# Two-layer decoder, first layer: the attention output chain in the scores' banks, and four pieces of TensorE work in another order

### What is the reference?

```python
# first block: RWKV
xr, xk, xv, xg = (x + xx * m for m in mixes)
r, k, v, g = xr @ W_r.T, xk @ W_k.T, xv @ W_v.T, sigmoid(xg @ W_g.T)
state = state * w + k[..., :, None] * v[..., None, :]      # per token
out = einsum('bhij,bhj->bhi', state, r)
y = (out * g) @ W_o.T
x = layernorm(x + layernorm(y) * gamma + beta)
# second block: cross attention, 16 heads of 64
q, K, V = x @ Wq.T, ctx @ Wk.T, ctx @ Wv.T
weights = softmax(q K^T / 8 + mask + causal)
x = layernorm(x + (weights @ V).reshape(...) @ Wo.T + bo)
# third block: experts
probs = softmax(x @ router_w.T); gate = top 4 of probs
x = layernorm(x + shared(x) + sum_r gate_r * (gelu(x @ up_r.T) @ down_r.T))
```

### What was edited?

The output chain of sequence 0 takes the bank (0 or 2) that the scores will need two heads later (`free`), begins at head 10 instead of 22 and is spread over the loop; three of the four turnings of sequence 1's outputs are done in the loop too, two of them behind the last scores. `rowproj(0, "y")` stands ahead of the last mix, mask rows and turned attention input ahead of the values of sequence 1, and the first two pairs of scores among sequence 1's queries, of which the last two pairs take the banks 6 and 7. The orders of ACT and DVE follow. The residual of sequence 0 is split into its sum (`added`) and its statistics.

```diff
@@ -56,7 +56,9 @@
 FAR = 3e38
 MID = P // 2
 UNITS = [(s, h) for s in range(NS) for h in range(AH)]
-OUT0 = AH + 6
+TURN0 = {4 * i + 10: 2 * i for i in range(AM // 2)}
+PROJ0, BACK0, ROUTE0 = AH + 8, AH + 14, AH + 16
+TURN1 = {AH + 10: 0, AH + 18: 2, AH + 20: 4}
 UPS = 16.0
 SBLK = 3 * P
 
@@ -520,23 +522,23 @@
                                                   src[:, t, k * P:k * P + P], ident[:, :])
                 ins.then_inc(*pe.up((key, s)))
 
-            def colproj(s, key, w, src, srcmark, m0, m1, ring=None):
+            def colproj(s, key, w, src, srcmark, m0, m1, ring=None, b=None):
 
                 for mark in srcmark:
                     eng.wait_ge(*pe.at(*mark))
                 for m in range(m0, m1, 2):
-                    o = take((key, s, m), (key, s, m, "out"), spot(RINGS[ring]) if ring else None)
+                    o = take((key, s, m), (key, s, m, "out"), spot(RINGS[ring]) if ring else b)
                     for j in range(2):
                         ins = group(o[:, j * T:j * T + T],
                                     [(w[:, k, (m + j) * P:(m + j) * P + P], src[:, k, :]) for k in range(KC)])
                     ins.then_inc(*pe.up((key, s, m)))
 
-            def colproj3(s, key, w, src, srcmark, m1):
+            def colproj3(s, key, w, src, srcmark, m1, m0=0, b=None):
 
                 for mark in srcmark:
                     eng.wait_ge(*pe.at(*mark))
-                for m in range(0, m1, 2):
-                    o = take((key, s, m), (key, s, m, "out"))
+                for m in range(m0, m1, 2):
+                    o = take((key, s, m), (key, s, m, "out"), b)
                     for j in range(2):
                         ins = group(o[:, j * T:j * T + T],
                                     [(w[:, k * AM + m + j, a_, :], src[:, b_, k, :])
@@ -622,6 +624,13 @@
                                      kq[:, t, m * P + 32 * j:m * P + 32 * j + 32], at[:, c0:c0 + P],
                                      start=False, stop=(m == KC - 1 and t == TT - 1 and q == 1))
                 ins.then_inc(*pe.up(("attn", s) if m == KC - 1 else ("mixed", s)))
+
+            def mask_bias(s):
+                o = take(("biasp", s), ("bias", s))
+                eng.wait_ge(*pe.at("mrow", s))
+                mm(o[:, 0:P], onesb[:, :], mrowb(s)[:, 0:P], start=True, stop=True)
+                ins = mm(o[:, P:SBLK], onesb[:, :], mrowb(s)[:, :], start=True, stop=True)
+                ins.then_inc(*pe.up(("biasp", s)))
 
             def attn_scores(n, s, m):
 
@@ -760,50 +769,60 @@
                 for u in range(len(RUNITS) + 2):
                     if u < len(RUNITS):
                         rwkv_scores(u)
+                    if u == len(RUNITS) + 1:
+                        rowproj(0, "y", wo, carve_r(0)["ag"], [("ag", 0)])
                     if u >= 3 and u % 2:
                         rwkv_mix(*RUNITS[u - 3][0:2])
-                for s in range(NS):
-                    rowproj(s, "y", wo, carve_r(s)["ag"], [("ag", s)])
+                rowproj(1, "y", wo, carve_r(1)["ag"], [("ag", 1)])
                 pe.stage("attn")
+
+                def queries(s, m0, m1, b=None):
+                    if g == 0:
+                        colproj(s, "Q", wq, zT[s], [("zT1", s, "out")], m0, m1, b=b)
+                    else:
+                        colproj3(s, "Q", wqh, z1h[s], [("zT1", s, "out"), ("halfq",)], m1, m0, b)
 
                 for s in range(NS):
                     if g == 0:
                         eng.wait_ge(*pe.at("rest"))
                         colproj(s, "K", wkk, cT[s], [("cT", s)], 0, AM)
+                    else:
+                        colproj3(s, "K", wkh, cTh[s], [("cTl", s), ("halfk",)], AM)
+                    if s == NS - 1:
+                        for s_ in range(NS):
+                            mask_bias(s_)
+                        for s_ in range(NS):
+                            transposes(s_, "zT1", z[s_], ("z1", s_))
+                    if g == 0:
                         val_whole(s)
                     else:
-                        colproj3(s, "K", wkh, cTh[s], [("cTl", s), ("halfk",)], AM)
                         eng.wait_ge(*pe.at("halfv"))
                         val_proj(s)
-                for s in range(NS):
-                    o = take(("biasp", s), ("bias", s))
-                    eng.wait_ge(*pe.at("mrow", s))
-                    mm(o[:, 0:P], onesb[:, :], mrowb(s)[:, 0:P], start=True, stop=True)
-                    ins = mm(o[:, P:SBLK], onesb[:, :], mrowb(s)[:, :], start=True, stop=True)
-                    ins.then_inc(*pe.up(("biasp", s)))
-                for s in range(NS):
-                    transposes(s, "zT1", z[s], ("z1", s))
-                for s in range(NS):
-                    if g == 0:
-                        colproj(s, "Q", wq, zT[s], [("zT1", s, "out")], 0, AM)
-                    else:
-                        colproj3(s, "Q", wqh, z1h[s], [("zT1", s, "out"), ("halfq",)], AM)
+                queries(0, 0, AM)
+                queries(1, 0, 4)
+                attn_scores(0, 0, 0)
+                queries(1, 4, 6, 6)
+                attn_scores(2, 0, 1)
+                queries(1, 6, 8, 7)
                 for n in range(len(UNITS) + 5):
-                    if n < len(UNITS) and n % 2 == 0:
+                    free = (n + 2 - n % 2) % 4
+                    if n in TURN0:
+                        turn_out(0, TURN0[n], free)
+                    if n in TURN1:
+                        turn_out(1, TURN1[n], free)
+                    if n == PROJ0:
+                        out_proj(0, free)
+                    if n == BACK0:
+                        transposes(0, "zT2", z2[0], ("z2", 0), free)
+                    if n == ROUTE0:
+                        router(0, free)
+                    if 2 < n < len(UNITS) and n % 2 == 0:
                         attn_scores(n, UNITS[n][0], UNITS[n][1] // 2)
                     if 0 <= n - 3 < len(UNITS):
                         attn_turn(n - 3, *UNITS[n - 3])
                     if 0 <= n - 5 < len(UNITS):
                         attn_values(n - 5, *UNITS[n - 5])
 
-                    if OUT0 <= n < OUT0 + AM // 2:
-                        turn_out(0, 2 * (n - OUT0), 4 + n % 2)
-                    if n == OUT0 + AM // 2:
-                        out_proj(0, 4 + n % 2)
-                    if n == OUT0 + 7:
-                        transposes(0, "zT2", z2[0], ("z2", 0), 4 + n % 2)
-                    if n == OUT0 + 9:
-                        router(0, 4 + n % 2)
                 eng.wait_ge(*pe.at("halves"))
                 pe.stage("moe")
                 for s in range(NS):
@@ -815,7 +834,7 @@
 
                         if s == 0:
                             if e == 0:
-                                for m in range(0, AM, 2):
+                                for m in range(6, AM, 2):
                                     turn_out(1, m)
                             if e == 2:
                                 out_proj(1)
@@ -1156,6 +1175,11 @@
                     if s == 0:
                         for s_ in range(NS):
                             ln_rstd(s_, "ln_1", TT)
+                    for s_ in range(NS) if s == NS - 1 else ():
+                        if g == 0:
+                            evict(("zT1", s_), flat(zT[s_]))
+                        else:
+                            evict(("zT1", s_), z1h[s_][:, 0].rearrange("p k t -> p (k t)"), outmark=("zT1h", s_))
                     for t in range(TT):
                         for j in range(2):
                             eng.wait_ge(*act.at("Vp", s, t, j))
@@ -1165,28 +1189,29 @@
                               scale=1.0 / ups).then_inc(
                                 *act.up(("Vp", s, t, j, "out")))
                     act.mark(("V", s, "out"))
-                for s in range(NS):
-                    if g == 0:
-                        evict(("zT1", s), flat(zT[s]))
-                    else:
-                        evict(("zT1", s), z1h[s][:, 0].rearrange("p k t -> p (k t)"), outmark=("zT1h", s))
-                for s in range(NS):
-                    QT = carve_a(s)[0][0]
-                    for m in range(0, AM, 2):
-                        evict(("Q", s, m), flat(QT[:, m:m + 2, :]), scale=AD ** -0.5 / ups)
-                for n in range(len(UNITS) + 4):
+
+                def queries(s, m):
+                    evict(("Q", s, m), flat(carve_a(s)[0][0][:, m:m + 2, :]), scale=AD ** -0.5 / ups)
+
+                for s in range(NS):
+                    for m in range(0, AM if s == 0 else 4, 2):
+                        queries(s, m)
+                for n in range(len(UNITS) + 5):
+                    if n in TURN0:
+                        turned(0, TURN0[n])
+                    if n in TURN1:
+                        turned(1, TURN1[n])
+                    if n == PROJ0 + 2:
+                        ln_rstd(0, "ln_2", TT)
+                    if n == BACK0:
```

(41 more changed lines are left out.)

### Where does the old version spend its time?

One profiled execution on the slowest core, in us unless ns is written; L12 is line 12 of the kernel. 1 busy time (PEld: TensorE's weight loads), 2 busy tenths in 40 slices (PEclk: granted clock), 3 DMA queues, 4 the chain that ended last, 5 costly groups with the idle time before them and its releaser, 6 DMA issues.

```text
span 1297.2 us, 22848 instructions
## 1 busy us (share of the span) xinstructions
PE 1187.7 (92%) x8404; PEld 988.4 (76%) x8404; DVE 830.5 (64%) x2630; ACT 648.9 (50%) x1363; POOL 153.4 (12%) x184
## 2 busy tenths in 40 slices
PE   3899899889889989979999988989999999999996
PEld 3767788766788877769876778877778787788875
DVE  5725437873646874645776445778778677788563
ACT  2236533235634224744233643438666776968663
POOL 4899302200000000000000000000000000000000
PEclk9999979999979999998999987989998899999898
DMA  8200000100000010000010200120000010000000
GB/s 313 85 17 1 1 1 1 49 17 1 2 1 1 1 53 14 2 1 1 1 34 17 68 1 1 41 82 25 1 1 25 1 33 25 1 18 26 26 17 17
DMA packets 21388, 33.27 MB, mean 26 GB/s; under 512 B 11424, under 2 KB 12192, under 8 KB 20128
## 3 DMA queue, kind: packets, MB, share of 16 engines
q1 hardware_dynamic: 21280, 31.82, 7.3%
HBM read 27.62 MB, written 4.19 MB: 25 GB/s over the span
## 4 chain that ended last, share of the span: by engine, by line
PE 74%; DVE 13%; ACT 8%; issue 3%; POOL 1%; DVEq 0%; ACTq 0%; POOLq 0%
PE ps L504 41%; PE ps L747 6%; PE ps L645 4%; PE ps L663 2%; PE ps L662 2%; DVE z L1589 2%; DVE arena L1779 2%; PE ps L661 2%; DVE arena L1406 2%; PE ps L637 1%; PE ps L635 1%; PE ps L608 1%; ACT L1263 1%; PE ps L621 1%; PE ps L886 1%
## 5 line engine op out<-in xcount | busy, mean ns | idle before, releaser
L504 PE MATMUL ps<-arena,wts 128*128 128x256 f16 (+1 forms) x1344 | 189.2, 295 | 20.6 <-ACTq L477 20.6
L504 PE MATMUL ps<-wts,arena 128*128 128x256 f32 (+2 forms) x1008 | 201.0, 357 | 3.8 <-ACT arena L1347 3.2
L504 PEld LDWEIGHTS ps<-arena,wts 128*128 128x128 f16 (+1 forms) x1344 | 153.2, 115 | 49.1 <-issue 20.5
L504 PEld LDWEIGHTS ps<-wts,arena 128*128 128x128 f32 (+1 forms) x1008 | 154.6, 155 | 41.3 <-ACT arena L1347 4.0
L1589 DVE SCALAR_TENSOR_TENSOR z<-ps,small,z 128x256 f32<-128x256 f32 x256 | 123.9, 484 | 41.3 <-PE ps L747 26.8
L1197 ACT ACTIVATE pq<-ps 128x512 f32<-128x512 f32 x72 | 43.0, 598 | 169.1 <-PE ps L504 169.0
L747 PE MATMUL ps<-wts,pq 128*128 128x256 f32 x512 | 120.8, 380 | 6.2 <-DVE z L1589 6.2
L747 PEld LDWEIGHTS ps<-wts,pq 128*128 128x128 f32 x512 | 92.6, 190 | 18.7 <-DVE z L1589 4.9
L645 PE MATMUL ps<-ident,pq 128*128 128x128 f32 x384 | 73.9, 306 | 33.1 <-DVE arena L1506 12.3
L1106 ACT ACTIVATE pq<-pq,nms 128x128 f32<-128x128 f32 x128 | 50.9, 398 | 92.1 <-DVE nms L1479 92.1
L1477 DVE CUSTOM_DVE_ANT_0 pq<-ps,mb 128x128 f32<-128x128 f32 x128 | 36.6, 286 | 86.0 <-PE ps L637 85.7
(11 more groups left out here) (286 smaller groups left out, 2402.3 us busy)
## 6 DMA issues: line engine op xcount, KB each, us to landing
cT<-in_cT SPq DMA_DIRECT2D x16, 256.0 KB, 2.7
wts<-in_up SPq DMA_DIRECT2D x1, 2304.0 KB, 15.5
wts<-in_down SPq DMA_DIRECT2D x1, 2304.0 KB, 20.5
xT<-in_xT SPq DMA_DIRECT2D x8, 256.0 KB, 4.0
xin<-in_x SPq DMA_DIRECT2D x8, 256.0 KB, 2.9
xmid<-xin SPq DMA_DIRECT2D x8, 256.0 KB, 2.0
wts<-in_w SPq DMA_DIRECT2D x2, 1024.0 KB, 5.0
wts<-in_c SPq DMA_DIRECT2D x16, 128.0 KB, 3.2
```

Source lines behind the costliest of these rows:

```text
L504: ins = mm(out_, l, r, start=(n == 0), stop=(n == len(pairs) - 1))
```

### How fast was the old version?

| | before |
|---|---|
| time, median of 3 runs | 1303.24 us (1300.55 to 1308.36) |
| time of the profiled execution | 1298.92 us, span 1297.2 us |
| TensorE busy (PE) | 1187.7 us, 92% |
| VectorE busy (DVE) | 830.5 us, 64% |
| ScalarE busy (ACT) | 648.9 us, 50% |
| mean granted TensorE clock | 0.944 of full speed |
| chain that ended last | PE 74%, DVE 13%, ACT 8%, issue 3% |

### What did the forecast say?

TensorE, busy for 92% of the span, was taken to bound the kernel. 30 us of stalls plus 15 us of clock make 45 us: 1303 - 45 = 1258 us, range 1240 to 1284.

### What happened to the run time?

Faster: a run takes 3.9% less time than it did.

| | before | after |
|---|---|---|
| time, median of 4 runs | 1304.43 us | 1251.55 us (1248.90 to 1254.52) |
| ratio, 95% interval | | 0.9613 (0.9572 to 0.9653) |
| span of the profiled execution | 1297.2 us | 1247.2 us |
| TensorE busy | 1187.7 us | 1156.8 us |
| mean granted clock | 0.944 | 0.969 |

The change made the kernel 3.9% faster. It was forecast at 1258 us. The medians are 52.9 us apart, the two profiled executions 50.0: the one of the kernel before was among its faster ones (clock 0.944). One run further down, of 1268.0 us with the RWKV projections put back, fell in a slower state and is left out of its times.

What follows compares the result with a forecast made beforehand.

Steps and rivals of the forecast that it cites:

- The stalls behind the chain: Attention loop: turns of heads wait for the output chain's drains in banks 4 and 5, 25.5 us over all turns.
- The projection moved ahead of the last mix: Ahead of the attention loop: a projection of about 1.9 us covers some 1.5 of a turn's 2.5 us stall.
- Input and first heads: Ahead of the loop: 1.3 us stall for the turned input's low half, about 1.6 us at the first heads, per turn.
- Sum of the stalls: First layer's four turns: of 38 us of TensorE stalls, 30 taken as gained, since ACT's order changes.
- The clock: Near the attention loop's end: about 75 us at half speed, up to 37 us lost; denser work regains 15.
- shifted ring of banks: Experts and untouched second layer: they wait, stalls are only handed on, ending at about 1312 us; chance of slower 0.03.

### Why was the prediction right, and where its terms were not?

**Outcome and cause.** The time fell from 1304.4 to 1251.6 us, ratio 0.9613, and 1258 us with a range of 1240 to 1284 had been forecast. The main cause is the output chain of sequence 0 leaving the two banks that the turned probabilities use, in an order that puts two heads between the taker of a bank and the next: that chain alone (banks, early start and spread together), on the kernel before, gave 1257.1 us. It works in two ways. TensorE idles 20.1 us less in the four attention stretches (48.9 to 28.8), and its matmuls there take 31.3 us less (500.1 to 468.8) because the clock no longer falls to half speed at the end of each attention loop. That is between the profiled executions, 50.0 us apart; the medians are 52.9 us apart.

**The stalls behind the chain: right in place and size.** The forecast read 25.5 us of waits of the turned probabilities behind the chain's drains, and expected them to go since the next taker comes some 2.9 us later. All four kinds are gone after, and so are 1.8 + 1.0 us behind ACT's drains at the same chain, which it had not counted. With the new order kept and only the banks put back, the kernel took 1314.1 us and idled 65.7 us in those stretches, 20.9 of them at the turnings themselves. The forecast did not see that moving three turnings of sequence 1 out of the experts leaves the fourth waiting 2.1 us in each of turns 1 to 3 (7.2 us in all, with 0.7 in turn 0) for a norm that DVE does behind the router's small operations.

**The projection moved ahead of the last mix: wrong.** The RWKV output projection of sequence 0 was to cover about 1.5 us in each turn, 6 us together. The wait before the last mix was read alone, and not what the projections hid themselves. In the old order, sequence 0's projection ran while DVE made the two products of sequence 1's input. Moved, it leaves that latency open: waits of 9.9 us over the four turns became 12.7 us. With the projections put back the kernel took 1252.6 us, the same within the intervals (0.9615 against 0.9613): it idled 4.6 us less in the four stretches and was busy 9.8 us longer at a lower clock, part of it in short falls behind that one wait.

**Input and first heads: half right.** Turned input and two pairs of scores were to be sent earlier, against waits of 1.3 and about 1.6 us in a turn. The 4.0 us behind the low half of the turned input are gone. The 6 us at the first heads are not: 0.9 + 0.7 us of a turn became 0.2 + 1.3. The latency of the first heads is that of the chain from scores over maximum and exponential to the turn and ACT's copy; two pairs of scores sent a few matmuls earlier do not fill it; ACT's copies of the last queries stand ahead of the exponentials of the first two heads. This front of the stage alone, on the kernel before, gave 1305.3 against 1303.3 us, which is no change.

**Sum of the stalls: mis-sized.** 30 us were counted, 20.1 measured. Of 38 us read, 13 were for the projection, the input and the first heads; the forecast's own terms (1.5, 1.3 and 1.6 us, the second in three turns) give 16, and only 4.0 of them came. By the waits, 25.5 + 4.0 + 1.8 + 1.0 us went, and 7.2 (last turning), 2.8 (projections), 1.0 (first heads) and 1.5 (values behind the RWKV norm) came, net 20.

**The clock: right in kind, half in size.** Falls to half speed behind stalls were read as part of the price, up to 37 us, and 15 were counted, with no run behind the choice. Measured are 31.3 us of busy time. That idle time causes them is shown by filler: with up to 36 matmuls in a turn put into the stalls of the kernel before, read by nothing, and no wait's cause removed, it took 1284.7 instead of 1305.6 us. Before the fall in turn 1 the kernel before had these rows (table by stretch, TensorE):

```profile
343.50:370.00 26.50, 19.42 (x167) 1.00 0.00 1
370.00:388.00 18.00, 17.07 (x85) 0.53 0.00 1
```

Clock (before the last two numbers) 1.00, then 0.53 on average: TensorE idled 7.1 of 26.5 us, then ran for some 17 us at 0.50 (1.2 GHz), through a time in which it was nearly always busy. What half speed costs is seen on one group of matmuls, the first expert projection of a turn, in the kernel before, at half speed and a little later at full speed:

```profile
590.52 2.76 PE L504 MATMUL ps<-arena,wts 128*128 128x256 f16 x12
...
596.01 1.47 PE L504 MATMUL ps<-arena,wts 128*128 128x256 f16 x12
```

The Trainium skill, in "TensorE: Matmul & The Clock Gate", Part 1, says that a hardware monitor gates TensorE's clock by how busy it has lately been; by that rule filler alone should keep the clock up, and the trace agrees: with filler the mean clock of the stretch in turn 1 rose from 0.94 to 1.00.

**The total came nearer than its terms, by luck.** 30 + 15 = 45 us was forecast, 20.1 + 31.3 - 1.4 = 50.0 us measured: a stall term too large by 10 and a clock term too small by 16 largely offset each other. The fear that the shifted ring of banks makes the second layer wait did not come true: all the rest of the program grew by 1.4 us.

**What stays open.** Why a given stall is followed by a fall is not settled. In the changed kernel, turn 2 has the same waits as turns 1 and 3, and of the three only it ran at half speed, near the start of its loop (busy time of PE, PEld, DVE, ACT and POOL, then the clock):

```profile
489.00:498.00 9.00, 7.51 (x67) 5.48 (x65) 3.60 (x24) 6.18 (x17) 0.00 (x0) 0.99 0.01 2
498.00:512.00 14.00, 14.00 (x71) 11.60 (x71) 4.98 (x28) 5.81 (x16) 0.00 (x0) 0.52 0.01 1
```

That makes turn 2 about 6 us longer than turns 1 and 3 (125.8 against 119.6 us). Nor is the total idle time the measure: with the old banks it was 65.7 us and the clock still higher than in the kernel before with 48.9. How the gain divides between the banks, the early start and the spread is open: the new order with the old banks was 8.5 us slower than the kernel before, but a chain in the scores' banks at the old heads was not tried.

### What carries over to other kernels?

Put a side chain of a loop in the buffer whose next taker is farthest away, and read its place in the order together with the buffer: the same order with the nearer bank was 62 us slower, a third of its idle time at turnings that stood right behind the last taker of their own bank. When work is moved ahead to fill a wait, ask what that work was hiding where it stood; here a wait of 9.9 us became two of 12.7. Price the stalls of TensorE with the granted clock behind them: a stretch at half speed can cost more than the stalls ahead of it (here 7.1 us of idle time ahead of some 17 us at half speed, an estimated 8.5 us lost), and a kernel with matmuls that nothing reads in its stalls shows at once how much hangs on it.

### What did the runs show of the hardware?

Adding work made the kernel faster: filler in the stalls, 23.4 us of matmuls in all, gave 1284.7 us instead of 1305.6. And the granted clock goes with the spread between runs of one program: of 13 runs of the kernel before, the fastest (1293.6 us) had a mean clock of 0.949 and the slowest (1308.5 us) 0.934.
